# Feed-forward pass over 1024 tokens at a time, with the down-projection weights loaded in column slices

### What is the reference?

```python
def _L0_ffn_ref(x, w_gate, w_up, w_down):   # w_gate, w_up: (3072, 1024); w_down: (1024, 3072), int32
    wg = _dequant(w_gate, x.dtype)
    wu = _dequant(w_up, x.dtype)
    wd = _dequant(w_down, x.dtype)
    gate = jnp.einsum('bsd,hd->bsh', x, wg)
    up = jnp.einsum('bsd,hd->bsh', x, wu)
    h = jax.nn.silu(gate) * up
    return jnp.einsum('bsh,dh->bsd', h, wd)
...
x = _layernorm(x + _L0_attn_ref(x, Wq, Wk, Wv, Wo), axis=-1)
x = _layernorm(x + _L0_ffn_ref(x, w_gate, w_up, w_down), axis=-1)
```

### Which lines change?

The pass length FFS goes from 512 to 1024 tokens, so there are two passes, and each loaded gate and up block serves two groups of 512 tokens (NH2 is 2). The resident wdb is replaced by two buffers of 128 output columns each; every pass loads all 8 column slices of the down weights, slice dc + 2 when the matmuls of slice dc are done. The accumulators in PSUM and the number of matmuls stay.

```diff
-    FFS = min(512, TOWN)
+    FFS = min(1024, TOWN)
...
-        wdb = ph_c.enter_context(nc.sbuf_tensor("wdb", [128, NHC * D], BF16))
+        wdd = [ph_c.enter_context(nc.sbuf_tensor(f"wdd{i}", [128, NHC * 128], BF16))
+               for i in range(2)]
...
+        def load_wd(dc, i):
+            nc.gpsimd.wait_ge(s_fpe.h, wdd_free[i])
+            s_wd2[i].inc(nc.gpsimd.dma_start(
+                wdd[i][:, :].rearrange("p (hc n) -> p hc n", hc=NHC),
+                wdT.rearrange("(hc p) n -> p hc n", p=128)[:, :, dc * 128:(dc + 1) * 128]), 16)
+            wdd_ready[i] = s_wd2[i].n
...
-                if hc == 1 and not wd_issued[0]:
-                    wd_issued[0] = True
-                    s_wd.inc(nc.gpsimd.dma_start(
-                        wdb[:, :].rearrange("p (hc2 n) -> p hc2 n", hc2=NHC),
-                        wdT.rearrange("(hc2 p) n -> p hc2 n", p=128)), 16)
...
-            if fs == 0:
-                nc.tensor.wait_ge(s_wd.h, s_wd.n)
             nc.tensor.wait_ge(s_fdve.h, s_fdve.n)
+            load_wd(0, 0)
+            load_wd(1, 1)
             dps_free = [0, 0]
             for dc in range(NCH):
+                wi2 = dc % 2
                 for nh in range(NH2):
...
+                    if nh == 0:
+                        nc.tensor.wait_ge(s_wd2[wi2].h, wdd_ready[wi2])
                     last = None
                     for hc in range(NHC):
                         last = nc.tensor.matmul(
-                            dps[i][:, :], wdb[:, hc * D + dc * 128: hc * D + dc * 128 + 128],
+                            dps[i][:, :], wdd[wi2][:, hc * 128: hc * 128 + 128],
                             hbuf[:, hc * FFS + c0: hc * FFS + c0 + 512],
                             start=(hc == 0), stop=(hc == NHC - 1))
                     s_fpe.inc(last)
+                    if nh == NH2 - 1:
+                        wdd_free[wi2] = s_fpe.n
+                        if dc + 2 < NCH:
+                            load_wd(dc + 2, wi2)
```

More of the change, by code:

```diff
@@ L739, in build_program @@
         wg_free = [0, 0]
-        wd_issued = [False]
+        wdd_free = [0, 0]
+        wdd_ready = [0, 0]
+        s_wd2 = [s_wd, Sem(st, nc, "s_wdB")]
+        def load_wd(dc, i):
[4 more added lines that the diff above has]
+            wdd_ready[i] = s_wd2[i].n
         for fs in range(NFS):
```

### Where does the old version spend its time?

How to read it: one execution, slowest core, us unless ns; L and a number is a source line. 1 busy time by engine, 2 the same in 40 slices (tenths; PEclk the granted TensorE clock), 3 DMA queues, 4 the chain that set the end, 5 groups by cost and what they waited for, 6 DMA issues and landing times. The chain is left out here.

```text
span 2369.5 us, 22949 instructions; the slowest of 8 cores (2356.0 to 2369.5 us)
## 1 busy us (share of the span) xinstructions
PE 1702.9 (72%) x7240; PEld 639.7 (27%) x7240; DVE 614.9 (26%) x1452; ACT 828.2 (35%) x999; POOL 246.2 (10%) x301
## 2 busy tenths in 40 slices
PE   4769996899878898676766622768778867877941
PEld 2423331333213332111112200223223322322310
DVE  1243334333253332522122360101111111111143
ACT  0047766676546664367742310100000001010060
POOL 1100000000100001000000001220222122022000
PEclk9979997899859997578877856889778888978965
DMA  7753236223342332000005109892777388289103
GB/s 105 119 80 54 37 57 90 42 41 50 55 63 37 54 54 37 2 1 1 1 2 133 46 4 146 77 84 27 71 72 70 36 82 80 25 80 89 19 0 142
DMA packets 273473, 134.19 MB, mean 57 GB/s; under 512 B 202414, under 2 KB 263856, under 8 KB 272336
## 3 DMA queue, kind: packets, MB, share of 16 engines
q0 software_dynamic: 267584, 115.82, 40.7%
q1 hardware_dynamic: 5776, 16.91, 2.2%
HBM read 239.40 MB, written 8.65 MB: 105 GB/s over the span
## 5 line engine op out<-in xcount | busy, mean ns | idle before, releaser
L415 ACT ACTIVATE pt<-sp,cbias 128x1024 bf16<-128x1024 f32 (+3 forms) x640 | 624.2, 986 | 353.3 <-PE sp L403 340.5
L443 PE MATMUL op<-pt,vbuf 128*65 128x512 bf16 (+3 forms) x1280 | 374.1, 377 | 125.6 <-DVE pt L424 55.1
L771 PE MATMUL gps<-x1b,wgb 128*128 128x512 bf16 x768 | 249.6, 484 | 234.5 <-DMA wub<-wuT 222.8
L788 ACT ACTIVATE sgb<-gps 128x512 bf16<-128x512 f32 x96 | 57.3, 597 | 730.9 <-PE gps L771 730.9
L398 PE MATMUL sp<-qbuf,kbuf 64*128 64x512 bf16 (+3 forms) x640 | 237.1, 379 | 2.1 <-DVE cbias L324 2.1
L403 PE MATMUL sp<-qbuf,kbuf 64*128 64x512 bf16 (+3 forms) x640 | 237.3, 379 | 0.0
L792 DVE TENSOR_TENSOR hbuf<-sgb,ups 128x512 bf16<-128x512 bf16 x96 | 66.0, 687 | 585.3 <-PE ups L780 585.3
L780 PE MATMUL ups<-x1b,wub 128*128 128x512 bf16 x768 | 214.0, 429 | 0.0
L443 PEld LDWEIGHTS op<-pt,vbuf 128*65 128x65 bf16 x1280 | 120.4, 116 | 265.3 <-issue 221.0
L771 PEld LDWEIGHTS gps<-x1b,wgb 128*128 128x128 bf16 x768 | 84.7, 115 | 378.0 <-issue 329.5
L226 PE MATMUL pp<-xstg,wkb 128*128 128x512 bf16 x512 | 146.1, 403 | 39.5 <-DMA xstg<-xfm 39.5
(11 more groups left out here) (89 smaller groups left out, 1242.9 us busy)
## 6 DMA issues: line engine op xcount, KB each, us to landing
xstg<-xfm POOLq DMA_DIRECT2D x32, 1024.0 KB, 9.3
wgb<-wgT POOLq DMA_DIRECT2D x96, 256.0 KB, 4.8
wub<-wuT POOLq DMA_DIRECT2D x96, 256.0 KB, 5.5
xstg<-xq POOLq DMA_DIRECT2D x16, 1024.0 KB, 8.3
xres<-xq SPq DMA_DIRECT2D x32, 256.0 KB, 3.5
yout<-y SPq DMA_DIRECT2D x1, 8192.0 KB, 24.5
wdb<-wdT POOLq DMA_DIRECT2D x1, 6144.0 KB, 42.3
wqb<-wqT POOLq DMA_DIRECT2D x4, 512.0 KB, 6.6
```

What stands on the lines that cost most here:

```text
L415: s_exp.inc(nc.scalar.activation(pview, sview, AF.Exp, bias=cbias[pb][:, 0:1]))
L443: lastpv = nc.tensor.matmul(ops[hl][:, js * 128: 512], vbuf[pb][:, kb * VGW + (2 * hp + hl) * 65: kb * VGW + (2 * hp + hl) * 65 + 65], pt[ ...
L771: lastg = nc.tensor.matmul(gps[:, :], wgb[wi][:, m * 128:(m + 1) * 128], x1b[:, m * FFS + c0: m * FFS + c0 + 512], start=(m == 0), stop=(m ...
```

### How fast was the old version?

| | value |
|---|---|
| time, median of 3 runs | 2396.42 us (2394.18 to 2460.62) |
| profiled execution | 2370.6 us, its span 2369.5 us |
| PE busy over the span | 1702.9 us (72%) |
| idle of PE before gate matmuls (L771), DMA wub<-wuT as releaser | 234.5 us, of it 222.8 us |
| down matmuls (L807) | x768, 4.5 us idle before them |
| wgb and wub loads | x96 each, 256.0 KB each, median 4.8 and 5.5 us from issue to landing |
| wdb load | x1, 6144.0 KB, 42.3 us from issue to landing |
| granted TensorE clock, mean of core 7 | 0.822 |

### Faster or slower?

Faster: a run takes 12.5% less time than it did.

The changed kernel took 2090.83 us (median of 10 runs, the fastest 2084.34). Its ratio to the kernel before is 0.8748, 95% interval 0.8711 to 0.8786, so 12.5% faster; the forecast was 2111 us, 2070 to 2165 us. In some executions of either kernel the cores of one die run at a lower granted clock and take longer; the ratio and the experiments' ratios leave these out, so medians of whole sets of runs don't divide to them. On that basis the kernel before takes about 2390 us, and the gain is about 299 us.

A forecast was written before the change was run, and what follows sets the result against it. The prediction took gate and up loads to set the feed-forward stage's pace: 305 us saved there, stall included, less 10 us for down slices and perhaps 10 us at first slices, net 285 us, from 2396 to 2111 us, range 2070 to 2165 us.

The forecast's parts named there:

- The two-buffer loop of gate and up loads: Feed-forward stage before: a 7 us load plus one block's matmuls serve two blocks, over 6 us a block; 666 us in all.
- The stall: Feed-forward stage before: the load of wdb adds a wait of 44.77 us, which goes with the change.
- full speed, 1.74 us per eight matmuls: Gate and up after the change: four groups of eight per block, 6.96 us, about a load, so TensorE should seldom wait.
- The other side that the prediction named: Dense TensorE granted half speed: gate and up 666 us, down 166 us more, about 2560 us; slower by over 2%: chance 0.02.
- 361 us: Gate and up after the change: 48 blocks of 7.2 us, 346 us, plus 15 us for ramps and the cast of x1b.
- load of about 7 us: Gate and up loads: about 7 us each, 6.86 us in the chain of waits.
- 186 us: Down projection after the change: 176 us for slices plus perhaps 10 us at first slices, against 166 us before.
- 16 slices of 11 us: Down projection: slices land in 11 to 12 us against 10.4 us of matmuls; 176 us in all, 10 us more than before.
- 10 us of waiting at the first slices: Down projection: perhaps 10 us more at the first slice of each pass.
- 285 us forecast: Whole kernel: the net saving, from 2396 to 2111 us.
- the start from 2396 us: Whole kernel: the time before the change from which the net saving of 285 us was taken.

### Why was the prediction right?

**Main cause.** The two-buffer loop of gate and up loads set the pace of the feed-forward stage, and the change gives every load twice the matmuls. In the cycles of the two traces laid side by side, a load occupies 7.1 to 7.4 us from TensorE's release of the buffer to the first matmul on its contents (0.5 us to the issue, 0.9 us for the issue of wgb, 5.5 to 5.8 us from the issue of wub to its landing, 0.2 us to the first matmul). A buffer is free again only when its own matmuls are done, so two blocks take a load plus a block's matmuls: 7.1 + 6.3 = 13.4 us before for 2 x 16 matmuls, 7.4 + 7.1 = 14.5 us after for 2 x 32. With half the gate and up loads, each block of weights being used twice and the other half of the weights left out, and as many matmuls as before, the kernel before became 255 us faster (ratio 0.8931); with all 96 loads of each put back into the changed kernel it lost 263 us (2353.6 us against 2090.8).

**The stall.** The prediction said that the 44.77 us wait for gate and up weights behind the 6144 KB load of the down weights would go. It did. The 44.77 us are the landing of that pair of blocks; TensorE itself stood idle for 34.3 us of them, after a wait of 5.7 us for the other pair. With that load cut to 256 KB (most of the down weights left out, the matmuls as many) the kernel before became 36 us faster (ratio 0.9848), which is what the two waits, 40 us together, come to less one ordinary wait of 3.7 us. 255 and 36 us, each measured by itself, are 291 of the 299 us.

**The clock.** The prediction took full speed, 1.74 us per eight matmuls, for the gate and up matmuls after the change, and so counted the recovery of the clock without naming it. Before, the granted clock was 0.79 in a window of the second pass, in which TensorE waited for a load before every second block or so: in one cycle of 13.4 us the clock was 0.57, near 1.2 GHz, in the block after a wait of 3.7 us, and 1.00, 2.4 GHz, in the next one. The first eight matmuls after a wait took 3.57 us; after the change, with waits of 0.2 to 2.1 us but for the first of the stage, they took 1.89 us at a clock of 0.99. In the traces the stage became 295 us shorter: 97 us are busy time of the same matmuls (463.6 us, then 366.2 us), 195 us are idle time, with the stall in it. Filling the waits of the kernel before with 768 dead matmuls brought the clock to 1.00 and the kernel 70 us down (ratio 0.9709), with the same loads. These 70 us are the clock's worth with the loads as they were, after what the added matmuls themselves cost. The Trainium skill, page "TensorE: Matmul & The Clock Gate", section "HAM oscillation — how this bites in real kernels", describes this pattern: where the matmuls of a tile are shorter than the wait for the next transfer, every tile starts at the low clock. The trace of before agrees on the slow start after a wait, 3.57 us against 1.89 us for the same eight matmuls; it differs in that this came at about every second block only, and the matmuls between two waits took longer than the wait, 9.7 us against 3.7 us. The other side that the prediction named, half speed once TensorE is dense, did not come: 0.99 over 179 us of gate and up, 1.00 in both down projections.

**The terms.** For gate and up the prediction had 361 us, 48 blocks of 7.2 us and 15 us for ramps and casts; measured were 369 us (536.5 less 167.3). Its load of about 7 us was right in part by luck: it was one landing of 6.86 us, where the median of wub is 5.5 us, and it left out the 1.6 us of release, issue of wgb and start. For the down projection it had 186 us, 16 slices of 11 us and 10 us of waiting at the first slices; measured were 84.2 + 83.1 = 167.3 us, 1 us more than before. Both parts of that term were too large. The landing of a down slice was estimated from its bytes at 11 to 12 us and measured 8.2 us in the median, less than the 10.5 us of the 48 matmuls on the slice before it. And the first slices cost nothing, since GpSimd issued them ahead of the last gate and up matmuls, in the first pass at 1604.1 us, 15 us before the first down matmul. TensorE waited 1.0 us for slices in all. The two errors, 8 and 19 us, have opposite signs, so that the stage came out at 295 us against 285 us forecast; that is luck too. The time came out 20 us under the forecast: 10 us of that lie in the stage, and some 6 us in the start from 2396 us, where the ratio's basis is 2390 us.

**The slices are no gain of their own.** The same slices in passes of 512 tokens, where 24 matmuls (5.2 us) follow each slice, made the kernel about 61 us slower than before (ratio 1.0257). Their share of the gain is the stall, and the space on chip that they free: by the buffer sizes in the kernels 36 KB per partition, where the longer pass takes 32 KB more for hbuf and x1b. Whether the long pass would have fitted beside the resident matrix was not tried.

**What was not the limit.** The mean busy share of the DMA engines, 0.79 before, looks like a transfer limit. With four buffer pairs instead of two and all loads kept, the kernel before fell to 2183.5 us (ratio 0.9139): blocks of 4.1 to 4.3 us at 114 to 119 GB/s instead of 75. In the kernel before, GpSimd stood 590.6 us behind TensorE's up matmuls before it could issue the next load. So it was the loop, release to landing, that held the stage; halving the loads is one way out of it and prefetching deeper is another. How much is left when both are done was not tried.

### What carries over to other kernels?

Where two buffers are filled and used in turn, write down release to landing (L) and the matmuls per load (P): two blocks cost L + P as soon as L is longer than P, so either give each load more work until P reaches L, or add buffers. Count the clock with it: waits that come back again and again also made the matmuls behind them slow, here 97 of the 295 us in busy time, and 70 us in all when only the clock was brought back. A weight cut into slices was free where the work per slice was longer than its load (10.5 us on 8.2 us) and cost about 98 us where it was shorter (5.2 us); a single large load in a shared queue stalled what was queued behind it: here a landing took 44.77 us and TensorE stood idle for 34.3 us.

### What the hardware did that I had not expected

A DMA busy share near 0.8 was not near the limit: the share went to 1.25 to 1.29, with 114 to 119 GB/s, once more loads were in flight, while the median landing of wub grew only from 5.5 to 10.9 us with up to four pairs outstanding. I read the share as a measure of time with packets under way, not of capacity used; what it counts above 1 no run here shows, nor whether 119 GB/s is a limit.

Dead work made the kernel faster: 768 matmuls more, 186 us of busy time, and 70 us less in all.

Landing does not grow in proportion to bytes: 768 KB slices landed in 8.2 us, 256 KB blocks in 4.8 and 5.8 us, and a pair of these, 512 KB, in about 6.7 us from the first issue (0.9 and 5.8 us). The Trainium skill, page "DMA: Bandwidth & Descriptors", section "Anatomy of one DMA — SWDGE (gpsimd) path", has the same form, a fixed part and a part by bytes (2.0 us and 436 GB/s); by its figures, an estimate, they would be 3.8 and 2.6 us if the bytes written are counted, as the profile's KB do, and 5.6 and 3.2 us if the integers read are, twice as many bytes. These converting loads took longer by either count, and the measurement decides.
